# Cross-attention of a decoder layer: residual kept in PSUM through its layer norm, low parts of the keys moved behind eight row maxima

### What is the reference?

```python
def _L0_xattn_ref(q, k, v, Wq, bq, Wk, bk, Wv, bv, Wo, bo):   # HEADS 16, D_MODEL 512, IMG_MODEL 256
    qh = (q @ Wq + bq).reshape(B, LQ, HEADS, D_K).transpose(0, 2, 1, 3)
    kh = (k @ Wk + bk).reshape(B, LKV, HEADS, D_K).transpose(0, 2, 1, 3)
    vh = (v @ Wv + bv).reshape(B, LKV, HEADS, D_K).transpose(0, 2, 1, 3)
    attn = jax.nn.softmax(jnp.einsum('bhqd,bhkd->bhqk', qh, kh) * scale, axis=-1)
    out = jnp.einsum('bhqk,bhkd->bhqd', attn, vh)
    return out.transpose(0, 2, 1, 3).reshape(B, LQ, D_MODEL) @ Wo + bo

x = _layernorm(x + deltanet(x, ...))
x = _layernorm(x + _L0_xattn_ref(x, ctx_512, ctx_512, ...))   # ctx_512: 16 x 256 x 256
x = _layernorm(x + ffn(x, ...))
```

### Which lines change?

DVE's residual sum is written back into the PSUM bank of the output projection and no longer into the SBUF tile `x2`; the statistics and the normalisation read it there, and the normalisation writes `x2`. PE's first two weightings of a step, which write the same two banks, now wait for the normalisation of the half that was in the bank, where they waited for the last statistics of the first half and the sum of the second. DVE's four low parts of the keys follow the eighth row maximum and not the fourth.

```diff
@@ weigh (PE)
                 else:
-                    after(pe, y_s, b, 4, 1)
+                    after(pe, x2_s, b, g + 1, 1)
@@ residual, normed (DVE)
-                dve.tensor_tensor(x2[par][:, c, :], bank[4 + c][:, :], x2[par][:, c, :], ALU.add).then_inc(y_s.sem, 1)
+                dve.tensor_tensor(bank[4 + c][:, :], bank[4 + c][:, :], x2[par][:, c, :], ALU.add).then_inc(y_s.sem, 1)
                 after(dve, y_s, b, 3 * c + 1)
-                dve.bn_stats(stats[:, c, :], x2[par][:, c, :]).then_inc(y_s.sem, 1)
+                dve.bn_stats(stats[:, c, :], bank[4 + c][:, :]).then_inc(y_s.sem, 1)
...
-                dve.tensor_scalar(x2[par][:, c, :], x2[par][:, c, :], mv[:, c, 0:1], rs[:, c, :], ALU.subtract, ALU.mult)\
+                dve.tensor_scalar(x2[par][:, c, :], bank[4 + c][:, :], mv[:, c, 0:1], rs[:, c, :], ALU.subtract, ALU.mult)\
                    .then_inc(x2_s.sem, 1)
@@ step (DVE)
                 some(range(0, 2))
                 normalize(b, GROUPS - 1)
-                some(range(2, 4))
+                some(range(2, 8))
                 if ahead > 1:
                     low(mb_, par, k_his, 4, bk, k_hi, k_lo, k_los, kst_in)
-                some(range(4, 12))
+                some(range(8, 12))
                 if ahead > 1:
                     low(mb_, par, q_his, 0, bq, q_hi, q_lo, q_los, qst_in, lambda: some(range(12, 16)))
```

### What did one profiled run look like?

One profiled execution on the slowest core, in us unless ns is written; L12 is line 12 of the kernel. 1 busy time (PEld: TensorE's weight loads), 2 busy tenths in 40 slices (PEclk: granted clock), 3 DMA queues, 4 the chain that ended last, 5 costly groups with the idle time before them and its releaser, 6 DMA issues. The chain is left out here.

```text
span 1930.8 us, 39280 instructions
## 1 busy us (share of the span) xinstructions
PE 1772.0 (92%) x13736; PEld 1473.0 (76%) x13736; DVE 1187.7 (62%) x2059; ACT 698.8 (36%) x1450; POOL 618.8 (32%) x616
## 2 busy tenths in 40 slices
PE   3999999999999997689999999999769999999998
PEld 2778888888888875667777777777558989889896
DVE  5576777777777763467887887887734232333323
ACT  6444455544444431434434434434331111111111
POOL 3234444444444431234544544544500000000000
PEclk7899999999999997889999999999879999999999
DMA  4111211111111110735355445444160110101010
GB/s 137 22 32 46 56 51 41 41 42 42 41 42 54 44 41 23 204 86 140 105 128 132 112 122 132 118 116 120 40 214 23 43 44 22 43 22 43 22 44 23
DMA packets 165802, 137.68 MB, mean 71 GB/s; under 512 B 65136, under 2 KB 135792, under 8 KB 165744
## 3 DMA queue, kind: packets, MB, share of 16 engines
q1 hardware_dynamic: 165744, 136.93, 25.5%
HBM read 57.70 MB, written 28.31 MB: 45 GB/s over the span
## 5 line engine op out<-in xcount | busy, mean ns | idle before, releaser
L106 PE MATMUL f_bank<-f_xt_hi,f_w 128*128 128x256 f32 x1024 | 292.4, 286 | 1.8 <-DVE f_xt_lo L2050 1.8
L108 PE MATMUL f_bank<-f_xt_hi,f_w 128*128 128x256 f32 x1024 | 290.4, 284 | 0.0
L107 PE MATMUL f_bank<-f_xt_lo,f_w 128*128 128x256 f32 x1024 | 288.7, 282 | 0.0
L2060 DVE TENSOR_SCALAR f_hq<-f_bank,f_b 128x256 fp8e4<-128x256 f32 x128 | 61.7, 483 | 253.0 <-ACT f_hq L2016 252.3
L2016 ACT ACTIVATE f_hq<-f_bank,f_b 128x256 fp8e4<-128x256 f32 x128 | 60.5, 473 | 402.7 <-PE f_bank L108 402.7
L106 PEld LDWEIGHTS f_bank<-f_xt_hi,f_w 128*128 128x128 f32 x1024 | 193.9, 189 | 3.9 <-issue 2.1
L107 PEld LDWEIGHTS f_bank<-f_xt_lo,f_w 128*128 128x128 f32 x1024 | 194.6, 190 | 0.4
L108 PEld LDWEIGHTS f_bank<-f_xt_hi,f_w 128*128 128x128 f32 x1024 | 192.6, 188 | 0.0
L1681 DVE TENSOR_REDUCE c_mx<-c_bank 128x2 f32<-128x512 f32 x256 | 164.4, 684 | 36.6 <-PE c_bank L1420 36.6
L1595 ACT ACTIVATE c_pt<-c_bank 128x512 f32<-128x512 f32 x256 | 134.3, 642 | 92.3 <-PE c_bank L1437 69.4
L2121 POOL TENSOR_SCALAR f_va<-f_mv 128x1 f32<-128x1 f32 x32 | 7.9, 246 | 484.8 <-DVE f_mv L2076 481.9
(11 more groups left out here) (226 smaller groups left out, 4583.6 us busy)
## 6 DMA issues: line engine op xcount, KB each, us to landing
c_kst<-c_k_hi SPq DMA_DIRECT2D x128, 128.0 KB, 2.4
c_qst<-c_q_hi SPq DMA_DIRECT2D x128, 128.0 KB, 2.5
d_xt<-in_xt SPq DMA_DIRECT2D x16, 518.0 KB, 4.7
d_xn<-in_x SPq DMA_DIRECT2D x16, 512.0 KB, 3.6
x_scratch<-d_xn SPq DMA_DIRECT2D x16, 512.0 KB, 2.8
c_xr<-x_scratch SPq DMA_DIRECT2D x16, 512.0 KB, 3.7
c_kst<-c_k_lo SPq DMA_DIRECT2D x64, 128.0 KB, 2.3
c_qst<-c_q_lo SPq DMA_DIRECT2D x64, 128.0 KB, 2.4
```

Of the source, the lines that this page charges most:

```text
L106: pe.matmul(out, lhi, rhi, start=first, stop=False)
L107: pe.matmul(out, lhi, rlo, start=False, stop=False)
L108: return pe.matmul(out, llo, rhi, start=False, stop=last)
```

### How long did it take before?

| | before |
|---|---|
| time, median of 3 runs | 1931.73 us (1929.4 to 1934.31) |
| profiled execution: its time, its span | 1932.71 us, 1930.8 us |
| busy share of the span: PE, PEld, DVE, ACT, POOL | 92%, 76%, 62%, 36%, 32% |
| stretch from 800 to 1400 us (cross-attention): PE, DVE, ACT, POOL busy | 551.3, 465.1, 250.9, 279.7 us |
| granted PE clock in that stretch | 0.97 |
| the same, from 1500 to 1600 us (FFN): PE busy | 100.0 us of 100 |

### What did the forecast say?

The prediction took PE, busy nine tenths of each step of about 36.8 us, and rows of maxima with 0.25 us slack; 14 steps changed by -3.5 to +3.5 us in all, giving 1930.5 us, range 1923 to 1936.

### What happened to the run time?

New time over old: 1.0121, so slower.

The changed kernel takes 1955.36 us (median of 4 runs, 1953.9 to 1957.03) against 1932.07 us: a ratio of 1.0121 with a 95% interval of 1.0104 to 1.0139, 23 us slower. I had said 1930.5 us and no change.

What follows compares the result with a forecast made beforehand.

Steps and rivals of the forecast that it cites:

- the chain: SyncE's queue each step: low parts end about 3.6 us later, load at about 1125.1, rows at 1125.5 to 1125.8, before 1125.44.
- lands 2.1 us after its issue: Second row of maxima in SyncE's queue: issued at 1126.05, it lands 2.1 us later, at 1128.15.
- a step unchanged within 0.25 us either way: Each cross-attention step that still prepares keys keeps its length within -0.25 to +0.25 us; -3.5 to +3.5 us over 14 steps.
- 0.25 us of slack: Between the second row's landing at 1128.15 and the next scores load at 1128.40: 0.25 us.
- The strongest case for a slower kernel: Key DMAs push the maxima's rows back by 0.5 us more a step: 7 us, 1939 us; chance of slower 0.15.
- What PE gained by the move: PE's stall at scores for maxima 6 and 7 goes: up to 0.73 us a step, 10 us over 14, little arriving.
- The residual in PSUM: Normalisation's second half falls from 2.60 to 0.7 us; DVE gets 1.9 us back a step, none of it on the path.
- PE's new wait is met before it asks: PE's new wait, at the normalisation, is met before PE asks for it; no size given.

### Why was the prediction wrong?

**The cause.** SyncE issues its DMAs one after the other. The kernel is slower because the later low parts of the keys push the twelve key DMAs back, and with them the 512 KB load of the next x that stands behind them, until it is issued 0.44 us ahead of two 16 KB rows of maxima that the next step's scores wait for; before, it was 3.9 us ahead of them. Issued right behind that load the second row takes 3.6 us from issue to landing, where it took 2.1 us, and PE waits for it 21.3 us in 14 steps. The move of the low parts alone gives the whole loss (1954.14 us, ratio 1.0111); with the load of x issued ahead of the key DMAs the changed kernel takes 1926.27 us, ratio 0.9964 to the kernel before; and the kernel before, with the load held back until right ahead of the rows (which issues the rows 0.7 us later as well) and nothing else changed, takes 1967.65 us, and those 0.7 us a step are at most 10 of its 35 us.

**The step that failed.** The prediction had the chain right: the low parts end 3.6 us later, the key DMAs follow, eight us after the first of them comes the load, and right behind it the rows, 0.1 to 0.4 us later than before against the rest of the step (measured 0.39 us, against DVE's last maxima). It then said that the second row "lands 2.1 us after its issue", which was the median of the kernel before, and took that as a constant of the DMA. It wasn't one: in the kernel before the load had 3.9 us to itself ahead of the rows, and its own landing takes 3.7 us. The term was 2.1 us and measured 3.6 us. The forecast of a step unchanged within 0.25 us either way rested on it; the steps grew by 1.74 us on average. (By its own terms, rows 0.1 to 0.4 us later and 0.25 us of slack, the forecast should have read -0.2 to +0.1 us, and the steps that it gave as 36.8 us are 36.57 on average; neither matters beside the 1.5 us.) The strongest case for a slower kernel had been given 0.5 us a step, 1939 us. Its direction was right and its size a third of what came, and it had the rows issued later, not travelling longer.

The Trainium skill's page "DMA: Bandwidth & Descriptors" (section "Queues, rings and completion order") says that each DMA engine consumes a ring's descriptors in order and that a semaphore's increment lands only after every earlier write of that engine. By that rule the rows should wait for a load issued ahead of them and not for one behind, and these runs agree: 3.6 us with the load 0.44 us ahead, 2.1 us with it 0.85 us behind. They don't prove that order is all there is to it: with the rows right behind it the load itself took 4.4 us in the median and not 3.7, which the order of the two doesn't explain. Whether the rows wait their turn or share the DMA engines with a load that has a head start stays open.

**The sum of one step.** Compared with the kernel before, the rows are issued 0.39 us later after DVE has written the low part of the maxima (0.42 us behind its end, before 0.03) and travel 1.5 us longer. Two terms come off: 0.25 us of slack (the time by which the second row landed before PE asked for it), and the 0.34 us that PE gains by the move (a step of 36.18 us in the changed kernel with the load ahead of the key DMAs, 36.52 with the residual alone in PSUM). That is 1.3 us. Measured, 13 steps together grew by 22.7 us. In eight of them the granted clock is 1.00; they are 38.02 us long on average against 36.57 before, 1.45 us more, and at this rate 13 steps give 19 us. The other five have a granted clock of 0.96 and are 38.75 us long on average; their further 0.73 us each make the remaining 4 us. Two steps of the changed kernel, one after the other, by stretches: bounds, length, busy time of PE, PEld, DVE, ACT and POOL with the number of instructions, granted clock, DMA share and GB/s:

```profile
1105.16:1144.60 39.44, 36.50 (x285) 29.11 (x284) 28.18 (x44) 16.34 (x35) 17.63 (x16) 0.96 0.44 112
1144.60:1182.53 37.93, 34.40 (x277) 26.94 (x276) 28.18 (x44) 15.73 (x35) 17.63 (x16) 1.00 0.47 120
```

The first is 1.51 us longer at a granted clock of 0.96, with DVE's and POOL's busy time the same. Just ahead of that step's start PE had waited 1.75 us for the row, and the eight transposes behind the wait took 1.91 us where they took 1.04 a step later. The stretch of 6 us around them has a granted clock of 0.72 on average, so part of it ran at the lower level of 1.2 GHz:

```profile
1104.51 1.78 PE L1437 MATMUL c_bank<-c_qst,c_kst 98*128 98x256 f32 x8 [1.75 <-DMA c_qst<-c_m_lo]
...
1106.09 1.91 PE L1374 MATMUL c_bank<-c_ident,c_xr 128*128 128x128 f32 x8
```

```profile
1104.00:1110.00 6.00, 5.49 (x40) 4.85 (x40) 2.34 (x5) 3.61 (x8) 3.15 (x3) 0.72 0.88 203
```

No run here took this fall away alone, so the 4 us are worked out and not tested.

**What PE gained by the move.** The prediction took up to 0.73 us a step. It was about 0.34 us. The scores for maxima 6 and 7 lost the stall and run in 0.64 us, but those for 10 and 11 now take 1.10 us; from the second group of scores to the last PE needs 12.68 us where it needed 13.00. The prediction looked at the place that the low parts left and not at the one they came to.

**The residual in PSUM.** Here the prediction held. Alone it takes 1931.37 us, ratio 0.9995. The second normalisation takes 0.81 us and not 2.60 us, and DVE's wait for PE behind it grows from 1.30 to 3.15 us. The statement that PE's new wait is met before it asks held too: the profile of the changed kernel shows no wait of PE for the normalisation. The Trainium skill's page "SBUF — State Buffer" (section "Who interferes with whom") says that a fast two-port DVE instruction and a GpSimd instruction take turns at a port pair, the later one standing still for the whole of the other; the 2.60 us against POOL's 2.38 us that began 0.07 us earlier, and 0.52 us for the first half's normalisation without such a neighbour, agree. The Trainium skill's page "VectorE: DVE Perf Modes" (section "Why PSUM operands drop a tier") says that fp32 from PSUM runs at the plain rate, and the quiet normalisation did go from 0.52 to 0.78 us.

### What carries over to other kernels?

The time from a DMA's issue to its landing is no constant: before moving work that triggers DMAs, write down the order of the queue with the gaps, and for each small transfer that an engine waits for ask what large one will stand right ahead of it. A slack of 0.25 us behind a small DMA means that the gaps around it are part of the critical path. Put large prefetches ahead of a long run of other DMAs, not at its end, but look for who needs them. When work is moved away from a stall, follow the same pair of buffers forward to the place that the work moved to: it can hold them up there in the same way.

### What did the runs show of the hardware?

- A 16 KB row issued 1.05 us behind a 512 KB load on the same queue took 3.5 to 3.6 us to land (medians of 3.6, 3.5 and 3.5 us in three kernels). Issued 1.5 us behind the last of twelve 128 KB DMAs at 0.65 us intervals, or 0.85 us ahead of the load, it took 2.1 us.
- PE's wait for the row stood ahead of each of the 13 steps of the changed kernel. Behind waits of 1.52, 1.57, 1.60, 1.63 and 1.75 us the step had a granted clock of 0.96; behind others of 1.52, 1.62, 1.70, 1.75 and 1.88 us, and behind the three of about 1.3 us, it was 1.00. In the kernel before and in the one with the load ahead of the key DMAs, where this wait is missing on PE or under 1 us, all 13 steps ran at 1.00.
